# Transposes behind the products, and ScalarE's square ahead of a copy, in an attention and FP4 feed-forward kernel

## The diff under test

On TensorE the first transposes of h go behind the first up product, the second ones behind the second up product, and x's transposes behind the last part of the down product. On ScalarE, at the end of a round, the square of q and k goes ahead of the copy of x's high part. Both apply to the rounds before 72; the first only to those that run the gate products between the attention steps.

```diff
                     if m == 0:
                         gate(t2, 0)
+                        up(t2, 0)
                         h_transposes(t3, tb, 0)
-                        up(t2, 0)
                         if u - 1 != W_LAST:
                             weight_transposes(earlier[1])
                     if m == 1:
                         gate(t2, 1)
+                        up(t2, 1)
                         h_transposes(t3, tb, 1)
-                        up(t2, 1)
...
                     if m == 3:
                         down(t3, 1)
                         v_projection(ta)
+                        down(t3, 2)
                         x_transposes(tq)
-                        down(t3, 2)
...
                 exps(a, 6)
                 exps(a, 7)
+                square(ta)
                 xq_high(tq)
-                square(ta)
```

## The computation

```python
q, k, v = heads(tokens @ qkv_w.T + qkv_b)
q, k = normalise(rotate(q)), normalise(rotate(k))
attn = softmax(q @ k.T * 16 ** -0.5)
x = layernorm(x + (attn @ v) @ out_w.T + out_b)
gate, up = fp4(x) @ fp4(w_gate).T, fp4(x) @ fp4(w_up).T
y = fp4(silu(gate) * up) @ fp4(w_down).T
out = layernorm(x + y)
```

## Where the time went without the edit

| what | before |
|---|---|
| time, median of three runs | 1605.86 us |
| the profiled execution's own time | 1603.49 us |
| its span in the profile | 1601.7 us |
| granted TensorE clock, share of full | 0.989 |
| PE (TensorE matmul) busy | 1497.1 us, 93% |
| ACT (ScalarE) busy | 1332.0 us, 83% |
| DVE (VectorE) busy | 1235.8 us, 77% |
| POOL (GpSimd) busy | 905.3 us, 57% |
| chain that ended last, by engine | PE 68%, ACT 12%, DVE 9%, issue 8% |

### Profiler output for the unedited kernel

The page is one execution under the profiler, slowest core; times in us unless marked ns, Lnnn a source line. Parts: engine busy times, 40 slices in busy tenths (PEclk is TensorE's granted clock), DMA queues, the critical chain, the costliest instruction groups (busy, mean ns, idle before and its releaser), DMA issues.

```text
span 1601.7 us, 30756 instructions
## 1 busy us (share of the span) xinstructions
PE 1497.1 (93%) x10548; PEld 808.2 (50%) x10548; DVE 1235.8 (77%) x2757; ACT 1332.0 (83%) x1773; POOL 905.3 (57%) x807
## 2 busy tenths in 40 slices
PE   4678889999999999999999999999999999999876
PEld 3322234554555555555555555555555555555576
DVE  6765677788788878878888888878888887666895
ACT  2479789998989899898989998998989999899432
POOL 6745456656765666656765666666665664111232
PEclk9999999999999999999999999999999999999998
DMA  3322221222223222222223222222223222111110
GB/s 105 76 57 61 74 62 53 71 67 67 60 66 74 67 61 62 71 67 65 57 71 72 70 58 64 71 67 64 58 71 67 74 55 58 42 41 41 48 30 14
DMA packets 235243, 99.27 MB, mean 62 GB/s; under 512 B 158544, under 2 KB 226256, under 8 KB 235088
## 3 DMA queue, kind: packets, MB, share of 16 engines
q1 hardware_dynamic: 234656, 96.45, 23.9%
q10 hardware_dynamic: 432, 0.85, 0.2%
HBM read 38.01 MB, written 25.69 MB: 40 GB/s over the span
## 4 chain that ended last, share of the span: by engine, by line
PE 68%; ACT 12%; DVE 9%; issue 8%; SPq 1%; DMA 1%; POOL 1%; ACTq 0%; POOLq 0%; DVEq 0%
PE bank L428 29%; PE pv L420 20%; PE scores L405 13%; ACT prob L671 9%; PE bank L438 3%; DVE rot_c L903 1%; DVE x_v L834 1%; PE scores L428 1%; ACT xT_hi L679 1%; ACT qk L697 1%; DVE xT_lo L858 1%; DMA osum<-inverse_sums 1%; DVE h L839 1%; PE bank L435 1%; ACT rot_s L686 0%
## 5 line engine op out<-in xcount | busy, mean ns | idle before, releaser
L671 ACT ACTIVATE prob<-scores 128x1024 f32<-128x1024 f32 x1024 | 994.4, 1026 | 98.9 <-PE scores L405 94.7
L420 PE MATMUL pv<-prob,vbuf 128*32 128x512 f32 x4096 | 502.9, 604 | 0.0
L405 PE MATMUL scores<-qT,kT 64*128 64x512 f16 x2048 | 333.4, 386 | 31.0 <-ACT prob L671 29.2
L1193 POOL TENSOR_TENSOR rnorm<-ssqc,mhalf 128x32 f32<-128x32 f32 x64 | 355.2, 5550 | 5.4
L1220 POOL TENSOR_TENSOR ve<-mv,epsb 128x1 f32<-128x1 f32 x128 | 59.9, 468 | 406.1 <-DVE mv L942 314.3
L405 PEld LDWEIGHTS scores<-qT,kT 64*128 64x128 f16 x2048 | 81.1, 93 | 357.1 <-ACT prob L671 247.8
L420 PEld LDWEIGHTS pv<-prob,vbuf 128*32 128x32 f32 x4096 | 104.6, 109 | 247.7 <-issue 245.4
L259 POOL TENSOR_TENSOR qk<-rot_c,qk 128x512 f16<-128x512 f32 x112 | 131.2, 1193 | 153.5 <-ACT qk L697 153.5
L428 PE MATMUL bank<-wgu_hi,xqT_hi 128*128 128x352 f32 x456 | 168.4, 369 | 0.0
L428 PE MATMUL bank<-wgu_hi,xqT_lo 128*128 128x352 f32 x456 | 147.1, 323 | 0.0
L428 PE MATMUL bank<-wgu_lo,xqT_hi 128*128 128x352 f32 x456 | 147.0, 322 | 0.0
(11 more groups left out here) (122 smaller groups left out, 2909.1 us busy)
## 6 DMA issues: line engine op xcount, KB each, us to landing
attn_outT<-osb SPq DMA_DIRECT2D x64, 256.0 KB, 2.0
xT_s<-in_xT SPq DMA_DIRECT2D x64, 128.0 KB, 2.2
oraw<-attn_outT SPq DMA_DIRECT2D x128, 64.0 KB
osum<-inverse_sums SPq DMA_DIRECT2D x128, 64.0 KB
xb<-in_x SPq DMA_DIRECT2D x64, 128.0 KB, 2.6
out<-y SPq DMA_DIRECT2D x64, 128.0 KB, 2.4
h<-in_gate_up_w SPq DMA_DIRECT2D x11, 128.0 KB, 2.1
kT<-qk SPq DMA_TRANSPOSE x64, 3.1
```

What stands on the lines that cost most here:

```text
L405: last = pe.matmul(scores[:, p, ab, :], kT[rows, k_pair + p, j * P:(j + 1) * P], qT[rows, q_pair + p, :], start=True, stop=True, tile_posi ...
L420: last = pe.matmul(pv[r:r + 2 * HD, :], values, prob[:, (a * KB + j) % 3, hh, :], start=j == 0, stop=j == KB - 1, tile_position=(0, r))
L671: act.activation(prob[:, (a * KB + j) % 3, 2 * p:2 * p + 2, :], scores[:, p, :, :], ACT.Exp, scale=SM_SCALE).then_inc(S["act_exp"], 1)
L1193: pool.tensor_tensor(rnorm[:, t % 2, :], ssqc[:], mhalf[:].broadcast_to([P, 2 * H]), ALU.pow)\
```

## Expected

Neither TensorE nor the ScalarE and VectorE leg alone was taken to set the round; 6.4 us gain against 9.6 us loss, some paid back, net about +2 us, gave 1607 us, range 1593 to 1621 us.

## Timing with the edit

The edit cost 0.89% of the run time.

The change makes the kernel slower: 1617.59 us (median of 4 runs, 1616.75 to 1619.27) against 1602.92 us for the kernel before (median of 4 runs, 1599.81 to 1607.25). The ratio is 1.0089, with a 95% interval of 1.0070 to 1.0107.

What follows compares the result with a forecast made beforehand.

Steps and rivals of the forecast that it cites:

- no change that matters: Whole kernel: time within 0.5% of before, chance 0.46; faster by over 0.5% had 0.24, slower by over 0.5% had 0.30.
- the sum of about +2 us: Net over 48 steady rounds: gain 6.4 us on TensorE, loss 9.6 us on ScalarE, some of the loss paid back.
- a relief: Transposes of h on TensorE: where they used to wait for VectorE, the hidden wait pays back some of the 9.6 us.
- The gain at the seams: TensorE, products behind transpositions: three seams of 0.08 us go per round; 16 x 0.24 + 32 x 0.08 = 6.4 us.
- The price on ScalarE: Copy of h's high part follows later transposes; next exponentials start 0.3 us later in 32 rounds, a loss of 9.6 us.
- up's old end: TensorE, where the six up products ended before, about 837.43; the moved transposes were to end there, the copy 0.2 us later.
- the leg behind the first gate and up products: In two of three rounds the chain of waits leaves TensorE here for ScalarE and VectorE; TensorE has almost no slack.
- ScalarE's swap: End of a round on ScalarE: the square fills the wait for x's transposes; worth little, as ScalarE has gaps there.

## Review

### Why the prediction was right and wrong

The forecast was 1607 us with a range of 1593 to 1621 us, and "no change that matters" as the likeliest case; the time was 1617.59 us against 1602.92 us, 0.89% slower. The main cause is a new wait: the first up product, now ahead of the transposes of h, waits for VectorE's residual y, and everything behind it on TensorE waits with it. The range held the time by its width and not by the sum of about +2 us (which on 1605.86 us is 1608 rather than 1607): the likeliest case, within 0.5%, did not come about, and several steps failed.

- **The main cause was taken for a relief.** The prediction said that the moved transposes used to wait for VectorE, and that hiding this wait would pay part of the price back. It did not ask what the up product, now first behind the gate product, waits for: VectorE's y, the residual of the down product, which reads the PSUM bank that up overwrites and comes 0.41 us after v's bias, the result that the transposes need. TensorE waited for y in no round before and in 33 of 35 rounds after (19.1 us at its weight loads between 400 and 1200 us). The scores of the third attention step stand behind these instructions on TensorE. Counted from ScalarE's copy of the attention output in the same round, their mean start follows this: the later of 2.96 us and the start of v's bias + 2.03 us before (3.10 measured), the later of 2.96 us and the start of y + 2.06 us after (3.47 measured). With the first up product moved alone the kernel took 1616.83 us, and with all of the change but this move 1604.33 us, against 1604.82 us for the kernel before in the same set of runs. With y put ahead of v's bias on VectorE, TensorE's order as changed, it took 1608.36 us. So the wait for y is about two thirds of the loss. The rest goes with ScalarE's later copy of h, below, which no run isolated.
- **The gain at the seams is all but absent.** The first product behind transposes starts its successor later than the others do; three such seams of 0.08 us a round were to go, 6.4 us in all. In a quiet round before, one in which VectorE is not late, transposes took 0.36 us to the next start, the first product of up 0.24 us, and the last product 0.25 us until the scores: 0.85 us. In the changed order without a wait for y, these are 0.54 us for the transposes until the scores, and 0.16 us each at the first and at the last product: 0.86 us. The seam moved with the transposes. A round of the changed kernel with y put ahead of v's bias shows this, TensorE, 270 to 274 us:

```profile
271.08 0.32 PE L428 MATMUL bank<-wgu_lo,xqT_hi 128*128 128x352 f32 x1
271.24 0.32 PE L428 MATMUL bank<-wgu_hi,xqT_hi 128*128 128x352 f32 x1
271.40 0.32 PE L428 MATMUL bank<-wgu_hi,xqT_lo 128*128 128x352 f32 x1
...
272.04 0.32 PE L428 MATMUL bank<-wgu_lo,xqT_hi 128*128 128x352 f32 x1
272.20 0.60 PE L438 MATMUL bank<-ident,h 128*128 128x128 f32 x4
272.74 0.60 PE L405 MATMUL scores<-qT,kT 64*128 64x512 f16 x4
```

  At x's transposes it is the same: from the last product of v's projection to the next scores TensorE takes 1.03 us before and after (medians of 44 rounds). At the second transposes of h the stretch from scores to scores is 2.67 us before and 2.63 us after. With all moves but the first up product's, nothing was gained. A round of the kernel after in which VectorE is not late, TensorE, 1017 to 1028 us:

```profile
1022.30 0.32 PE L428 MATMUL bank<-wgu_lo,xqT_hi 128*128 128x352 f32 x1
1022.66 0.43 PE L428 MATMUL bank<-wgu_hi,xqT_hi 128*128 128x352 f32 x1
1022.93 0.33 PE L428 MATMUL bank<-wgu_hi,xqT_lo 128*128 128x352 f32 x1
```

  Here the first up product starts 0.36 us after the last gate product, 0.20 us more than in the round above, and its first product takes 0.27 us to the next start in place of 0.16: this is the wait for y, done at 1022.61 us.
- **The price on ScalarE was real but mis-sized.** ScalarE's copy of h's high part, which now follows later transposes, was to push the next exponentials by 0.3 us. They start 0.48 us later on the mean, but 0.37 us of that is the late scores; behind their scores they start 0.60 us in place of 0.49 us, so the copy's own share is 0.11 us. The estimate had the copy start 0.2 us after up's old end; it starts about 0.1 us after the scores.
- **What held.** In the leg behind the first gate and up products, TensorE and ScalarE have little slack: in rounds in which y was done within 1.8 us of ScalarE's copy of the attention output, these exponentials moved from 3.46 to 3.82 us and the round from 22.31 to 22.61 us (means of 31 rounds before, 34 after). And ScalarE's swap was worth little: with it, the second transposes and x's transposes moved, and the first up product left in place, the ratio was 0.9999 (0.9988 to 1.0011).

TensorE's products ran in program order: in one round of the kernel after, v's bias, which the transposes need, was done at 816.65 us, but they stood until 818.18 us behind the up product, which started at 817.11 us, when y was done. The Trainium skill, page "TensorE: Matmul & The Clock Gate", section "Step-by-step: what each phase is for", says that only weight loads are pulled ahead and matmuls keep program order; the trace agrees in that round on the order of the products.

The profiled spans differ by 13.2 us, and the 47 full rounds between some 265 and 1345 us by 16.2 us. The stretch ahead of these rounds was 4.4 us shorter in the profile after; between the five other profiles it varies by 2.8 us, and why it is shorter here is not shown.

### What to carry to other kernels

Before reordering an in-order queue, list for each moved instruction what it waits for and when that arrives: the place behind a product belongs to the instruction whose inputs come first, and work that is ready there hides the wait of the next. A buffer that is to be overwritten is such an input, though the data flow does not show it. A change of order on one engine can call for the opposite order on the engine that feeds it, as y and v's bias showed in both kernels.

### What the runs showed of the hardware

In the kernel after, y was done within 1.8 us of ScalarE's copy of the attention output in 34 of 47 rounds, and after 1.9 to 3.0 us in the other 13. In 7 of these 13 one instruction of VectorE is long; in the other 6 its normalisation of x (L949) takes 0.90 to 1.33 us, in the 34 rounds 0.40 to 0.78 us. The low part of the attention output (L924) takes 0.42 us in most rounds of the kernel after, but 1.50 us in 7 of 43 between 330 and 1300 us. All 7 overlap GpSimd's cosine product (L268), and none of the 36 short ones does; before, 5 long ones all overlap it, and so do 3 of 38 short ones. In the 12 long ones GpSimd had started first, by 0.10 to 0.19 us; in the 3 short ones VectorE had, by 0.12 to 0.14 us, and there GpSimd's product took 1.45 us. VectorE in a round of the kernel after in which y was late:

```profile
813.87 1.50 DVE L924 TENSOR_TENSOR onT_lo<-oraw,onT_hi 128x256 fp32r<-128x256 f32 x1
```

GpSimd in the same round:

```profile
813.70 1.39 POOL L268 TENSOR_TENSOR rot_c<-qk,cosb 128x512 f32<-128x512 f32 x1
```

VectorE's instruction ended at 815.37 us, 0.28 us behind GpSimd's end at 815.09 us, and it was 0.28 us in all 12 long ones, as if VectorE stood still while GpSimd worked. The Trainium skill, page "SBUF — State Buffer", section "SBUF: two separate sides", says that a VectorE instruction with two SBUF inputs and a GpSimd instruction that reads SBUF hold a shared port pair in turn, each for its whole length; the trace agrees, with 1.50 us in place of 0.42 us. The change did not make this lateness, but in a late round TensorE now stands until y comes, some 0.4 us longer than until v's bias.
